# Last tile of a DLRM tower: the order of its layers, four PSUM banks for its first layer, and broadcasts from eight copies

## The chip, the cores and the metric

One core of a Trainium2 chip. The metric is the device time of one execution in microseconds, lower is better; a kernel is run several times and the median is taken.

## What is computed

For 2048 samples, 26 embedding rows of 128 numbers are taken from 26 tables (1000 to 125,000 rows), and with the dense features they make 27 vectors a sample. All products between two of the 27 vectors go, beside the dense features, into a perceptron with layers of 512, 256 and 1.

```python
e = jnp.stack([tbl_0[ids[:, 0]], ..., tbl_25[ids[:, 25]]], axis=1)
sd = jnp.einsum('bfd,bd->bf', e, r_dense_features)
ss = jnp.einsum('bfd,bgd->bfg', e, e)
pairs = ss[:, iu, ju]
z = jnp.concatenate([r_dense_features, sd, pairs], axis=1)
h = jnp.concatenate([z, r_dense_features], axis=1)
h = jnp.maximum(h @ W_top1 + b_top1, 0.0)
h = jnp.maximum(h @ W_top2 + b_top2, 0.0)
y = h @ W_top3
```

Everything is float32 at the borders; the products with tables and weights run on a high and a low part (fp32r), those of the last tile's layers on plain float32.

## The kernel before

The samples are cut into 8 tiles of 256, each in two halves of 128. Every engine has its own program, written out by hand, with semaphores between them; nothing is scheduled by a planner, so an instruction that waits holds up all that stands behind it on its engine or queue.

- **GpSimd** gathers the 16 big tables' rows, one indirect DMA for a table and half of a tile (256 in all, L432), into `rows[0]` and `rows[1]`.
- **SP** broadcasts the ids of the 10 small tables to all partitions, two tables at a time (`load_spread`, L299, 5 a tile, 256 KB each). The first tile's ids come by way of TensorE instead. From the ids VectorE makes one-hot matrices (L905), and TensorE multiplies them with the tables in SBUF (`look_up`, L474 and L476): five looked-up blocks a tile.
- **Turned blocks**: TensorE transposes gathered rows, four tables at a time and four blocks a half (`turn`, L488). Each of the blocks goes to one of four banks `ps_v`, and ScalarE (L721) or VectorE (L919) copies it to `vectors`.
- **Products**: `multiply(t, k, part)` (L505) makes the 27 x 27 products, 64 small matmuls a part, two parts for each of the four batches `k` of a tile, into two banks `ps_g`. ScalarE (L728) copies batches 0 and 2, VectorE (L926) batches 1 and 3. Batches 2 and 3 are the second half of the tile.
- **Regrouping**: products go out to memory and come back in another order (`regroup_out`, `regroup_back`; in the last tile a half at a time with `half_out`, L322, and `half_back`, L333, nine transfers back).
- **Layers** of tile t - 1 run inside tile t: `layer1(t-1, m)` has 12 matmuls (L520, L521, L529, L537), m = 0 to 3, `layer2(t-1, m)` has 12 (L520, L521, L553), m = 0 and 1, `layer3` one (L560, two passes). Their results go by two banks `ps_h` in turn; ScalarE takes them (L749, L750, L753, L755), VectorE makes the low part (L947) and weighs layer 2 (L955, L958).
- **Last tile**: its own layers follow a half at a time, in plain float32: `half_layer1` (one dense matmul, L574, and three with pairs, L578, each two passes), `half_layer2` (L589), `half_layer3` (L595), with `half_layer_out` on ScalarE (L766, L769, L771) and `half_weigh` on VectorE (L968, L971), all by the same two banks `ps_h`.

TensorE's order at the end (L656 on) is: products (1, 1), the four turned blocks of the second half, products (2, 0), layer 1 part 3 of the tile ahead, products (2, 1), (3, 0), (3, 1), both layers 2 of the tile ahead, first part of the first half's layer 1, layer 3 of the tile ahead, the rest of the two halves.

## Time and profile before

| | |
|---|---|
| median of 3 runs | 378.95 us (378.68 to 380.09) |
| the profiled execution, its own time | 380.32 us |
| its span, first to last instruction | 378.5 us |
| TensorE busy | 335.1 us (89%) |
| GpSimd busy | 267.2 us (71%), 256 gathers |
| VectorE busy | 215.1 us (57%) |
| ScalarE busy | 124.6 us (33%) |
| DMA | 46.56 MB, mean 123 GB/s |

GpSimd is busy for about 0.94 us for each gather and needs 0.3 us between two, which isn't counted as busy; the two together make up nearly all of the span up to its last gather. TensorE is busy throughout, with matmuls that overlap, so that its share is not a share of its peak.

### The profile page before, as it was taken

To read this page: it belongs to the slowest core of one execution; us is meant where nothing else is said; L and a number is where in the kernel's file an instruction comes from. 1 tells how busy PE (TensorE), PEld (TensorE's weight loads), DVE (VectorE), ACT (ScalarE), POOL (GpSimd) and SP (SyncE) were. 2 spreads that over 40 slices of the span, in tenths; PEclk is the share of its full clock that TensorE was granted. 3 is DMA by queue.
4 is the path that set the end of the run, shared out by engine and by line. 5 is a ranking of instruction groups with operands and counts; after the bars stand their busy time and mean duration, and the time that the engine had idled before them with its cause. 6 is when DMAs were issued, how large, how long until landed. Compare 5 with 4: busy or idle time off the path is not lost.

```text
span 378.5 us, 14024 instructions
## 1 busy us (share of the span) xinstructions
PE 335.1 (89%) x6260; PEld 313.2 (83%) x6260; DVE 215.1 (57%) x464; ACT 124.6 (33%) x233; POOL 267.2 (71%) x260
## 2 busy tenths in 40 slices
PE   1987677996979997999979999999999989996986
PEld 1876676895879996999869989999999978996875
DVE  3899484853248652694538653893379445852110
ACT  6796201442212341124302343234323332233132
POOL 5777777887777777777777777777777777775000
PEclk9999969998989998799999999999999999999699
DMA  7667494754456413574157523654376326452110
GB/s 254 202 197 230 77 173 109 198 84 117 83 148 143 123 53 80 154 152 111 51 133 174 108 82 85 194 123 91 64 185 149 98 59 172 120 162 90 38 56 0
DMA packets 38614, 46.56 MB, mean 123 GB/s; under 512 B 9738, under 2 KB 32540, under 8 KB 38556
## 3 DMA queue, kind: packets, MB, share of 16 engines
q1 hardware_dynamic: 27329, 28.30, 30.1%
q0 software_dynamic: 8192, 16.79, 16.7%
q8 instruction: 49, 0.80, 0.9%
q10 hardware_dynamic: 3035, 0.59, 0.9%
q14 instruction: 9, 0.07, 0.1%
HBM read 38.57 MB, written 7.09 MB: 121 GB/s over the span
## 4 chain that ended last, share of the span: by engine, by line
PE 46%; POOL 35%; issue 14%; DMA 2%; ACT 2%; POOLq 0%; DVE 0%; SPq 0%; DVEq 0%
POOL rows L432 35%; PE ps_v L474 10%; PE ps_v L476 10%; PE ps_g L505 7%; PE ps_h L520 4%; PE ps_v L488 4%; PE ps_h L521 3%; DMA rows<-in_tbl,idx 1%; PE ps_h L578 1%; PE ps_h L537 1%; PE ps_h L553 1%; PE ps_h L589 1%; DMA rows<-in_small_tables 1%; PE ps_h L574 1%; PE ps_h L560 1%
## 5 line engine op out<-in xcount | busy, mean ns | idle before, releaser
L432 POOL DMA_INDIRECT rows<-in_tbl,idx x256 | 267.0, 1043 | 80.2 <-issue 76.2
L474 PE MATMUL ps_v<-onehot,table_hi 128*128 128x256 f32 x608 | 153.3, 292 | 3.9 <-DVE onehot L905 3.7
L476 PE MATMUL ps_v<-onehot,table_lo 128*128 128x256 f32 x608 | 149.7, 287 | 0.0
L474 PEld LDWEIGHTS ps_v<-onehot,table_hi 128*128 128x128 f32 x608 | 118.9, 196 | 5.5 <-issue 3.4
L476 PEld LDWEIGHTS ps_v<-onehot,table_lo 128*128 128x128 f32 x608 | 119.2, 196 | 0.0
L905 DVE TENSOR_SCALAR onehot<-spread,rown_sb 128x512 fp32r<-128x512 int32 x216 | 96.0, 501 | 13.3 <-PE ps_v L476 10.4
L721 ACT COPY vectors<-ps_v 128x512 f32<-128x512 f32 x70 | 44.2, 648 | 158.2 <-PE ps_v L476 123.4
L505 PE MATMUL ps_g<-vectors 128*32 128x27 f32 x4096 | 57.1, 200 | 18.3 <-issue 17.2
L505 PEld LDWEIGHTS ps_g<-vectors 128*32 128x32 f32 x4096 | 48.4, 116 | 29.0 <-issue 21.3
L905 DVE TENSOR_SCALAR onehot<-staging,rown_sb 128x512 fp32r<-128x512 int32 x96 | 42.4, 497 | 10.5 <-PE ps_v L476 5.3
L947 DVE TENSOR_TENSOR r_lo<-work,r_hi 128x256 fp32r<-128x256 f32 x28 | 11.9, 426 | 59.3 <-ACT r_hi L750 47.8
L488 PE MATMUL ps_v<-eye_sb,rows 128*128 128x128 f32 x256 | 38.8, 286 | 6.0 <-DMA rows<-in_tbl,idx 4.3
L488 PEld LDWEIGHTS ps_v<-eye_sb,rows 128*128 128x128 f32 x256 | 29.2, 144 | 10.3 <-DMA rows<-in_tbl,idx 5.2
L919 DVE COPY vectors<-ps_v 128x512 f32<-128x512 f32 x32 | 21.9, 685 | 14.5 <-PE ps_v L488 14.5
L749 ACT ACTIVATE work<-ps_h,b_sb 128x256 f32<-128x256 f32 x28 | 13.3, 476 | 40.9 <-PE ps_h L537 40.9
L521 PE MATMUL ps_h<-pairs_hi,w_lo 128*128 128x256 f32 x84 | 21.8, 287 | 0.0
L520 PE MATMUL ps_h<-pairs_hi,w_hi 128*128 128x256 f32 x84 | 21.8, 287 | 0.0
L520 PE MATMUL ps_h<-r_hi,w_hi 128*128 128x256 f32 x56 | 17.8, 317 | 0.0
L926 DVE COPY work<-ps_g 128x432 f32<-128x432 f32 x16 | 9.7, 606 | 12.5 <-PE ps_g L505 12.4
L520 PEld LDWEIGHTS ps_h<-pairs_hi,w_hi 128*128 128x128 f32 x84 | 16.3, 194 | 0.0
L521 PEld LDWEIGHTS ps_h<-pairs_hi,w_lo 128*128 128x128 f32 x84 | 16.3, 193 | 0.0
L521 PE MATMUL ps_h<-r_hi,w_lo 128*128 128x256 f32 x56 | 15.8, 282 | 0.0
(75 smaller groups left out, 303.9 us busy)
## 6 DMA issues: line engine op xcount, KB each, us to landing
grams_out<-work SPq DMA_DIRECT2D x7, 864.0 KB, 4.5
spread<-in_looked_ids SPq DMA_DIRECT2D x23, 256.0 KB
rows<-in_tbl,idx POOLq DMA_INDIRECT x256
staging<-in_looked_ids SPq DMA_DIRECT2D x12, 256.0 KB
staging<-in_small_tables SPq DMA_DIRECT2D x5, 512.0 KB, 4.7
work<-in_small_tables SPq DMA_DIRECT2D x3, 512.0 KB
rows<-in_small_tables SPq DMA_DIRECT2D x2, 512.0 KB, 4.1
half_grams_out<-work SPq DMA_DIRECT2D x2, 432.0 KB, 2.7
```

The lines of the kernel that those rows point to most:

```text
L432: nc.gpsimd.indirect_dma_start(rows[u][:, v, :], None, tables[f], bass.IndirectOffsetOnAxis(ap=idx[:, t, u, f:f + 1], axis=0),).then_inc(r ...
L474: nc.tensor.matmul(to, table_hi[:, l, chunk, :], a, start=chunk == 0 and h == 0, stop=False, skip_group_check=True)
L476: last = nc.tensor.matmul(to, table_lo[:, l, chunk, :], a, start=False, stop=chunk == CHUNKS - 1, skip_group_check=True)
L488: last = nc.tensor.transpose(ps_v[number % V_BANKS][:, n * P:(n + 1) * P], rows[u][:, v, :], eye_sb[:])
L505: last = nc.tensor.matmul(ps_g[k % GRAM_BANKS][c * COLUMNS:(c + 1) * COLUMNS, q, 0:VECTORS], vectors[:, first:first + 2 * COLUMNS - 1:2], ...
L520: nc.tensor.matmul(to, w_hi, a_hi, start=first, stop=False)
L521: nc.tensor.matmul(to, w_lo, a_hi, start=False, stop=False)
L721: nc.scalar.copy(to, frm).then_inc(vectors_out[bank], 1)
L749: nc.scalar.activation(r1[:, step % 2, :], frm, ACT.Relu, bias=bias)
L905: last = nc.vector.tensor_scalar(onehot[:, unit % RING, c, :, :], spread_place(unit_number(t, pair)), rown_sb[:, chunk:chunk + 1], None, A ...
L919: nc.vector.tensor_copy(to, frm).then_inc(vectors_out[bank], 1)
L947: nc.vector.tensor_tensor(r1_lo[:, m, :], r1[:, m % 2, :], r1_hi[:, m, :].bitcast(F32), ALU.subtract).then_inc(r1_split, 1)
```

## The change

Four parts.

1. **Order.** On TensorE, in the last tile, layer 1 (part 3), both layers 2 and layer 3 of the tile ahead are put between the turned blocks of the second half; the four parts of products of batches 2 and 3 follow one another behind the last turned block. ScalarE's and VectorE's orders follow this, and SP stores the tile ahead before it sends the second half out.
2. **Banks.** The first layer of the halves uses the four banks `ps_v`, one for each m, with semaphores of its own (`half_layer`, `half_layer_read`). So the four dense matmuls (`half_dense`) stand ahead of the wait for regrouped pairs, and only layers 2 and 3 of the halves still take turns in `ps_h`.
3. **Copies.** SP writes eight copies of the small tables' ids into memory (`ids_copies`), ordered by tile, behind the loads of W1.
4. **Broadcasts** of tiles 2 to 7 wait for the copies and read them: 16 partitions from each copy, 2 KB in one run for a partition, where it was 128 partitions from one place in two runs of 1 KB. Tile 1's broadcasts stay.

```diff
@@ load_spread
-            queue.dma_start(spread_place(n), looked_ids[2 * pair:2 * pair + 2, t * TILE:(t + 1) * TILE]
-                         .partition_broadcast(P)).then_inc(spread_in[n % SPREADS], 16)
+            if t < 2:
+                queue.dma_start(spread_place(n), looked_ids[2 * pair:2 * pair + 2, t * TILE:(t + 1) * TILE]
+                             .partition_broadcast(P)).then_inc(spread_in[n % SPREADS], 16)
+            else:
+                queue.wait_ge(ids_copied, COPIES * 16)
+                runs = ids_copies[:, t, 2 * pair:2 * pair + 2, :].rearrange("r h s -> r (h s)")
+                queue.dma_start(spread_place(n).rearrange("p h s -> p (h s)"),
+                             runs[:, None, :].to_broadcast([COPIES, P // COPIES, 2 * TILE])).then_inc(spread_in[n % SPREADS], 16)
@@ block.sync
+            for r in range(COPIES):
+                sp.dma_start(ids_copies[r], looked_ids.rearrange("l (t s) -> t l s", t=tiles)).then_inc(ids_copied, 16)
...
             half_back(sp, 0, range(len(ROWS)))
+            store(tiles - 2)
             half_out(sp, 1)
             half_back(sp, 1, LAST_BY_SP)
-            store(tiles - 2)
@@ block.tensor
-            def half_layer1(u, m):
-                c = slice(m * P, m * P + P)
-                to, done = half_free(u, m)
+            def half_dense(u, m):
+
                 if (u, m) == (0, 0):
                     pe.wait_ge(last_weights_in, 32)
                     pe.wait_ge(last_summed, 1)
                     pe.wait_ge(x_in[(tiles - 1) % 2], ((tiles - 1) // 2 + 1) * 16)
-                nc.tensor.matmul(to, last_wd[:, c], x[:, (tiles - 1) % 2, u * P:(u + 1) * P], start=True, stop=False)
+                if u > 0:
+                    pe.wait_ge(half_layer_read, (u - 1) * M1 + m + 1)
+                nc.tensor.matmul(ps_v[m][:, 0:P], last_wd[:, m * P:m * P + P], x[:, (tiles - 1) % 2, u * P:(u + 1) * P],
+                                 start=True, stop=False)
+
+            def half_layer1(u, m):
                 if m == 0:
                     pe.wait_ge(half_regrouped[u], MOVES * 16)
                 for k in range(KC):
-                    last = nc.tensor.matmul(to.rearrange("p (c q) -> p c q", c=CGROUPS), last_w1[:, k, c],
-                                            half_pairs[:, u, :, k, :], start=False, stop=k == KC - 1)
-                last.then_inc(done, 1)
+                    last = nc.tensor.matmul(ps_v[m][:, 0:P].rearrange("p (c q) -> p c q", c=CGROUPS),
+                                            last_w1[:, k, m * P:m * P + P], half_pairs[:, u, :, k, :],
+                                            start=False, stop=k == KC - 1)
+                last.then_inc(half_layer, 1)
...
             multiply(t, 1, 1)
-            turn(t, 1, range(GB))
-            multiply(t, 2, 0)
+            turn(t, 1, [0])
             layer1(t - 1, 3)
-            multiply(t, 2, 1)
-            multiply(t, 3, 0)
-            multiply(t, 3, 1)
-            for m in range(M2):
-                layer2(t - 1, m)
-            half_layer1(0, 0)
+            turn(t, 1, [1])
+            layer2(t - 1, 0)
+            turn(t, 1, [2])
+            layer2(t - 1, 1)
             layer3(t - 1)
-            for m in range(1, M1):
-                half_layer1(0, m)
-            for m in range(M2):
-                half_layer2(0, m)
-            half_layer1(1, 0)
-            half_layer3(0)
-            for m in range(1, M1):
-                half_layer1(1, m)
-            for m in range(M2):
-                half_layer2(1, m)
+            turn(t, 1, [3])
+            for k in range(BATCHES // SUBS, BATCHES):
+                multiply(t, k, 0)
+                multiply(t, k, 1)
+            for u in range(SUBS):
+                for m in range(M1):
+                    half_dense(u, m)
+                if u > 0:
+                    half_layer3(u - 1)
+                for m in range(M1):
+                    half_layer1(u, m)
+                for m in range(M2):
+                    half_layer2(u, m)
             half_layer3(1)
@@ block.scalar
+            layer_out(t - 1, 3)
+            layer_out(t - 1, M1)
+            block_out(t, turned_block(1, 2))
+            layer_out(t - 1, M1 + 1)
+            layer_out(t - 1, M1 + M2)
             gram_out(t, 2)
-            layer_out(t - 1, M1)
-            layer_out(t - 1, M1 + 1)
             half_back(act, 1, LAST_BY_ACT)
...
@@ block.vector
             gram_out(t, 1)
+            split_r1(t - 1, M1 - 1)
             block_out(t, turned_block(1, 1))
-            block_out(t, turned_block(1, 3))
-            split_r1(t - 1, M1 - 1)
-            gram_out(t, 3)
             for m in range(M2):
                 weigh(t - 1, m)
+            block_out(t, turned_block(1, 3))
+            gram_out(t, 3)
```

## Rows read from the trace of the kernel before

**Rows 1.** the page: chain that ended last by line; costliest group of instructions

```profile
POOL rows L432 35%; PE ps_v L474 10%; PE ps_v L476 10%; PE ps_g L505 7%; PE ps_h L520 4%; PE ps_v L488 4%; PE ps_h L521 3%; DMA rows<-in_tbl,idx 1%; PE ps_h L578 1%; PE ps_h L537 1%; PE ps_h L553 1%; PE ps_h L589 1%; DMA rows<-in_small_tables 1%; PE ps_h L574 1%; PE ps_h L560 1%
...
L432 POOL DMA_INDIRECT rows<-in_tbl,idx x256 | 267.0, 1043 | 80.2 <-issue 76.2
```

**Rows 2.** timeline of TensorE: start, us, line, output, count, [idle before and releaser]

```profile
306.94 0.66 PE L488 MATMUL ps_v<-eye_sb,rows 128*128 128x128 f32 x4 [1.03 <-DMA rows<-in_tbl,idx]
...
341.95 0.39 PE L520 MATMUL ps_h<-x_hi,wd_hi 128*128 128x256 f32 x1
...
343.58 1.79 PE L505 MATMUL ps_g<-vectors 128*32 128x27 f32 x128
345.30 1.53 PE L488 MATMUL ps_v<-eye_sb,rows 128*128 128x128 f32 x12
349.73 0.66 PE L488 MATMUL ps_v<-eye_sb,rows 128*128 128x128 f32 x4 [2.90 <-DMA rows<-in_tbl,idx]
351.32 1.07 PE L505 MATMUL ps_g<-vectors 128*32 128x27 f32 x64 [0.94 <-issue]
...
355.19 2.55 PE L505 MATMUL ps_g<-vectors 128*32 128x27 f32 x192
357.67 0.39 PE L520 MATMUL ps_h<-r_hi,w_hi 128*128 128x256 f32 x1
...
360.52 0.28 PE L553 MATMUL ps_h<-r_lo,w_hi 128*128 128x256 f32 x1
```

**Rows 3.** timeline of TensorE: layers 1 and 2 of the halves

```profile
365.38 0.39 PE L574 MATMUL ps_h<-x,rows 128*128 128x128 f32 x2
365.61 0.83 PE L578 MATMUL ps_h<-work,staging 128*128 128x128 f32 x6
366.28 2.00 PE L589 MATMUL ps_h<-vectors,rows 128*128 128x128 f32 x16
...
373.33 2.00 PE L589 MATMUL ps_h<-vectors,rows 128*128 128x128 f32 x16
```

**Rows 4.** timeline of VectorE: weighing of layer 2 of the tile ahead

```profile
361.35 0.49 DVE L958 SCALAR_TENSOR_TENSOR work<-work,w_sb 128x256 f32<-128x256 f32 x1 [1.08 <-ACT work L753]
```

**Rows 5.** page, TensorE's timeline, and its windows: us, busy (instructions) per engine, clock, DMA

```profile
PE 335.1 (89%) x6260; PEld 313.2 (83%) x6260; DVE 215.1 (57%) x464; ACT 124.6 (33%) x233; POOL 267.2 (71%) x260
...
q8 instruction: 49, 0.80, 0.9%
...
45.45 1.34 PE L505 MATMUL ps_g<-vectors 128*32 128x27 f32 x97 [2.31 <-issue]
...
65.31 0.69 PE L505 MATMUL ps_g<-vectors 128*32 128x27 f32 x53 [1.43 <-issue]
...
194.41 0.64 PE L505 MATMUL ps_g<-vectors 128*32 128x27 f32 x48 [2.60 <-issue]
...
149.56:194.40 44.84, 41.88 (x757) 39.63 (x757) 25.38 (x55) 12.38 (x24) 34.21 (x34) 0.93 0.48 113
194.40:237.50 43.10, 42.25 (x844) 39.85 (x844) 26.44 (x59) 12.38 (x24) 33.33 (x33) 1.00 0.46 117
```

**Rows 6.** timeline of SP's queue: regrouping of the second half comes back

```profile
360.90 2.04 SPq L333 DMA_DIRECT2D work<-half_grams_out  x6
```

**Rows 7.** windows after the last gather: busy times, then PEclk, DMA share and GB/s

```profile
350.30:357.10 6.80, 5.86 (x221) 5.53 (x224) 1.12 (x2) 1.36 (x3) 0.00 (x0) 0.50 0.14 31
364.00:365.00 1.00, 1.00 (x11) 1.00 (x11) 0.00 (x0) 0.31 (x1) 0.00 (x0) 1.00 0.03 4
```

**Rows 8.** window under a broadcast, and a gather of GpSimd within it

```profile
273.00:274.00 1.00, 1.00 (x24) 0.91 (x20) 0.00 (x0) 0.00 (x0) 0.69 (x2) 1.00 0.87 89
...
273.51 0.94 POOL L432 DMA_INDIRECT rows<-in_tbl,idx  x1 [0.31 <-issue]
```

**Rows 9.** timelines of SP's queue and of VectorE in the first tiles

```profile
44.65 5.80 SPq L380 DMA_DIRECT2D staging<-in_w_pairs  x9
...
61.09 3.25 DVE L905 TENSOR_SCALAR onehot<-spread,rown_sb 128x512 fp32r<-128x512 int32 x8
```

More of the change, by code:

```diff
@@ L93 @@
 SPREADS = 3
+COPIES = 8
 RAW_BANKS = 3
@@ L262, in build_dlrm_tower @@
         last_summed = sem("last_summed")
+        half_layer = sem("half_layer")
+        half_layer_read = sem("half_layer_read")
         pairs_hi_out = sem("pairs_hi_out")
@@ L336, in half_step @@
         def half_step(u, step):
-            return step_number(tiles - 1, u * STEPS + step)
+            return step_number(tiles - 1, u * (M2 + 1) + step - M1)
         def in_half(bank):
@@ L756, in layer_out, with half_layer1_out @@
                 last.then_inc(layer_read[number % 2], 1)
+            def half_layer1_out(u, m):
+                act.wait_ge(half_layer, u * M1 + m + 1)
+                if (u, m) == (0, 0):
+                    act.wait_ge(products, tiles * BATCHES)
+                nc.scalar.activation(last_r1[:, u, m, :], ps_v[m][:, 0:P], ACT.Relu, bias=b1_sb[:, m:m + 1]
+                                     ).then_inc(half_layer_read, 1)
             def half_layer_out(u, step):
@@ L761, in half_layer_out @@
                 frm = in_half(number % 2)
-                if step < M1:
-                    bias = b1_sb[:, step:step + 1]
-                    if (u, step) == (0, 0):
-                        act.wait_ge(products, tiles * BATCHES)
-                    last = nc.scalar.activation(last_r1[:, u, step, :], frm, ACT.Relu, bias=bias)
-                elif step < M1 + M2:
+                if step < M1 + M2:
                     m = step - M1
@@ L855, in _ @@
                 block_out(t, turned_block(1, 0))
+                if t == tiles - 1:
+                    break
                 block_out(t, turned_block(1, 2))
                 layer_out(t - 1, 3)
-                if t == tiles - 1:
-                    break
                 layer_out(t - 1, M1)
@@ L863, in _ @@
             t = tiles - 1
+            layer_out(t - 1, 3)
[3 more added lines that the diff above has]
+            layer_out(t - 1, M1 + M2)
             gram_out(t, 2)
-            layer_out(t - 1, M1)
-            layer_out(t - 1, M1 + 1)
             half_back(act, 1, LAST_BY_ACT)
-            half_layer_out(0, 0)
-            layer_out(t - 1, M1 + M2)
-            for step in range(1, M1):
-                half_layer_out(0, step)
+            for m in range(M1):
+                half_layer1_out(0, m)
             for m in range(M2):
                 half_layer_out(0, M1 + m)
-            half_layer_out(1, 0)
             half_layer_out(0, M1 + M2)
-            for step in range(1, STEPS):
+            for m in range(M1):
+                half_layer1_out(1, m)
+            for step in range(M1, STEPS):
                 half_layer_out(1, step)
```

5 lines of the change are left out of this document (3 added, 2 removed).

## The prediction

> **What bounds the kernel now.** I read the chain that ended last first, then the queue it names, then who waits at the end. The chain gives 35% of the span to GpSimd's gathers; GpSimd issues 256 of them at 1043 ns plus 0.30 us between two, and it has little other idle time (80.2 us in all, 76.2 of it between two issues) [rows 1]. So up to there the kernel is bound by 256 x (1.04 + 0.30) = 344 us of issuing, with TensorE close behind: it waited for gathered rows at 306.94 (1.03 us) and then had no such wait until 349.73 (2.90 us) [rows 2]. The last 31 us belong to TensorE and to round trips through ScalarE, VectorE and DMA: last turned block, four parts of products, layers 2 of the tile ahead, and the two halves of the last tile [rows 2, 3]. The reader is to see in rows 2 that the 2.90 us are idle, while layer 1 (part 3) and both layers 2 of the tile ahead are queued behind them with nothing to wait for but one another.
>
> **What the reordering moves.** Everything ahead of 345.30 stays in order on TensorE. From there I lay out its new queue.
> 1. The turned blocks took 12 transposes in 1.53 us, 0.5 a block; layer 1 at full clock 1.63 (341.95 to 343.58); the two layers 2 began at 357.67, their last matmul at 360.52, so 1.49 each [rows 2]. Three blocks, one layer 1 and two layers 2: 1.5 + 1.63 + 2.98 = 6.1, TensorE is at 351.4. The last rows are there at 349.73, so this work covers the old idle time and overshoots it by 1.7 us.
> 2. Layer 3 now stands ahead of the last turned block and needs layer 2's result by way of ScalarE and VectorE. Before, the last matmul of layer 2 began at 360.52 and, by way of ScalarE, VectorE wrote from 361.35 to 361.84 [rows 2, 4]: 1.36 us from the end of issue to an operand that TensorE can read, with nothing else queued. So layer 3 at 352.8, with 0.4 for itself 353.2. What stands behind this wait is the last turned block and with it all that follows.
> 3. Last turned block, VectorE's copy, first product: 349.73 to 351.32 before, 1.6 [rows 2]. Products start at 354.8, 3.5 us later than before. ScalarE's copy of block 2 now stands behind the results of layer 1 and of the first layer 2, and VectorE's weighing ahead of the last block's copy; their inputs come in that same order, each piece is about half a microsecond [rows 4] and all are done before layer 3, so I cost them at nothing. The cover is the wait of step 2; without it each would cost its 0.5.
> 4. Four parts of products follow one another. 128 matmuls took 1.72 (343.58 to 345.30), a part is 0.86, four are 3.4: 358.2 without a stop. Before, the last three ended at 357.67, behind a layer 1 at half clock.
> 5. **The stop in the products.** TensorE reads its instructions in pieces: 12,520 matmuls and weight loads against 49 pieces are 256 to a piece [rows 5]. A part is 128 of them in 0.86 us, far faster than any other stage. In the trace TensorE stops in the midst of products for no releaser, for 2.60 us at 194.41; the stop before that is 757 pairs back, which is 1514 instructions and the waits that are instructions of their own, or six pieces. The two places where four parts follow one another today are in the first tile, and both stop: 97 matmuls before the end of 256 for 2.31 us, and 53 before it for 1.43 [rows 5]. The change makes a third such place. Counting on by 256 with the waits, I find the new tail's stop some 14 instructions before the end of the fourth part. Today's tail has only three parts in a row and the same place falls into layer 2. I price it between 0 and 2.60 and take 1.9, the middle of the two like cases: products end at 360.1. If it falls just behind them instead, the products end at 358.2 but TensorE still stands until 360.1, which costs nearly the same, as below.
> The Trainium skill ("Runtime: NRT & Kernel Launch", Instruction fetch mechanics) says that blocks of 256 instructions are refilled ahead and that this is hidden by the pace of dispatch. By that rule the stop would be nothing, which is the first rival below; for products the trace disagrees, with the stops just named.
> 6. Second half's round trip. Before: products done at 357.67, VectorE's copy and the way out, the way back issued from 360.90 on, DMA share down to 0.03 in 364 to 365 [rows 2, 6, 7]. That is 7.3 us from products to operands, so 367.4. Meanwhile TensorE does the first half: dense parts 0.22 each and layer-1 parts 0.67 each (0.89 together, 365.38 to 366.28), layer 2 1.85 (2.00 less the last matmul's own length), the dense parts of the second half, layer 3 with a short wait 0.5: 0.9 + 2.7 + 1.85 + 0.9 + 0.5 = 6.8, free at 366.9 [rows 3]. The transfer is late by 0.5; the first layer of the second half starts at 367.4.
> 7. Then 4 x 0.67 = 2.7, layer 2 1.85, and from its end the same tail as before, 373.33 + 1.85 to 378.5 = 3.3 [rows 3]. End at 375.3. If the stop falls behind the products, the transfer is there at 365.5 and TensorE at 366.9 rules: 374.8.
> The four banks save the waits between the half layers and ScalarE, so none is in the sum. SP now waits for layer 3's result ahead of sending the second half out; with layer 3 at 352.8 and the half at 360.8 that is covered by 7 us, and bare it would cost that result's half microsecond.
> 8. **Clock.** After the idle 2.90 the granted clock was 0.50 from 350.3 to 357 [rows 7], that is 1.2 GHz for about 7 us; layer 1 took 2.87 (351.32 + 1.0 to 355.19, where the products go on) in place of 1.63. The new queue has shorter stops (1.4, 1.1, then 1.9), and a stop of 2.60 at 194.41 left the clock at 1.00 [rows 5]. Bounds: 0, and half of a first half at the slow rate (3.4 of work x 0.76 = 2.6 less the 0.5 of slack, 2.1). I take 0.4.
> Sum: 375.7, against 378.5 before.
>
> **What the broadcasts change.** 30 of 35 broadcasts (tiles 2 to 7) read eight copies. Today one holds the DMA engines at a share of 0.87 while only 89 GB/s move [rows 8]; it should get shorter. Who would gain? GpSimd no: a gather in that stretch takes 0.94, its usual least [rows 8]. VectorE no: its one-hots of the tile wait for TensorE. TensorE: its stops in steady tiles could shrink, but the chain shows GpSimd as the bound and TensorE waiting for rows again at 306.94 [rows 2, 5]; that gives back only the 1.03 spent there or nothing. The copies add eight issues to SP's queue behind the nine weight loads, which took 5.80 us from 44.65 on, so about 5 us more. Two broadcasts of tile 1 and then the regrouping of the first tile are queued behind them: the first broadcast goes from 50.5 to about 56 and is used at 61.09 [rows 9], so some 5 us of slack swallow it; bare, it would cost them. Their 0.64 MB at the mean of 123 GB/s on the page are 5.2 us of transfers beside gathers: bounds 0 and 5.2 us on GpSimd. Nearest is the broadcast of rows 8, under which gathers keep their pace, so I take 0. The new wait of SP for the copies stands ahead of the broadcasts of tile 2, over 15 us later, and costs nothing.
>
> The profiled execution took 380.32 at a span of 378.5; the median of the runs is 378.95. A span of 375.7 is 2.8 less: 376.2.
>
> **Rivals.**
> - No stop in the products (nothing waits for an instruction piece): products end at 358.2, the transfer at 365.5, end at 373.4, minus 5.1, so 373.9. For it: three parts in a row pass without a stop today from 355.19 on [rows 2]. Against it: both runs of four stop.
> - The steady tiles get shorter too: faster broadcasts and fewer long gathers (mean 1043 against 940 ns, 26 us in all) pull the gathers forward by 1 to 4 us: 372 to 375. Against: gathers at their least under a broadcast [rows 8].
> - No net change: the copies hold GpSimd up by 1.3 to 3.4 of their 5.2 us, and it has no slack: 377.5 to 379.6.
> - Slower: TensorE stays at 1.2 GHz from the stop on. Half layers then take 1.76 times as long (2.87 / 1.63): 6.8 + 4.5 us become 19.9, from 360.1 to 380.0, and the end is at 383.3, by the median 383.8. It costs 0.43 of each microsecond at 1.2 GHz, so it decides for slower from about 12 us on; the stretch in rows 7 is about 7.
>
> **How the numbers follow.** Forecast 0.55, no stop 0.17, shorter tiles 0.10, no net change 0.12, slower 0.06. Within the forecast, stop and clock at their bounds give 374.5 to 378, so a quarter of it lies above 377.05. Differences under 0.5% (1.9 us) can't be told from none. Faster 0.68, same 0.25, slower 0.07. The range reaches from the middle of the shorter tiles to the long end of no net change, 372.5 to 379.6.
>
> **What would show it.** Right: TensorE without a stop from 345 to about 351, then idle over 1 us ahead of layer 3 (L560's new line) with rows long landed; a gap of 1.4 to 2.6 us for no releaser near the end of the fourth part; regrouping of the second half some 2 us later than before (out at about 360.8); broadcasts' high DMA share gone after tile 1 with GpSimd's mean unchanged near 1043. Wrong: four parts in 3.4 us without a gap; last gather issued earlier than 346 or later than 349; a granted clock near 0.5 in the half layers.

## The result, and the profile after

The changed kernel takes 381.25 us (median of 20 runs, 377.32 to 384.41) beside 378.16 us of the kernel before (20 runs on the same chip, 374.99 to 381.35). The ratio is 1.0084, 95% interval 1.0062 to 1.0105: slower by 0.8%, where 376.2 us had been forecast. The profiled execution took 382.31 us at a span of 380.5 us.

From the page of the changed kernel (lines of parts 2, 4 and 5), to be held against [rows 1, 5]:

```profile
DMA packets 35239, 47.22 MB, mean 124 GB/s; under 512 B 9562, under 2 KB 25324, under 8 KB 35180
...
POOL 41%; PE 38%; issue 16%; DMA 3%; ACT 0%; DVE 0%; POOLq 0%
...
L447 POOL DMA_INDIRECT rows<-in_tbl,idx x256 | 266.6, 1041 | 80.2 <-issue 77.7
...
L520 PE MATMUL ps_g<-vectors 128*32 128x27 f32 x4096 | 56.0, 199 | 14.4 <-issue 13.1
...
L503 PE MATMUL ps_v<-eye_sb,rows 128*128 128x128 f32 x256 | 40.3, 288 | 12.2 <-DMA rows<-in_tbl,idx 10.5
```

The last two groups on the page of the kernel before:

```profile
L505 PE MATMUL ps_g<-vectors 128*32 128x27 f32 x4096 | 57.1, 200 | 18.3 <-issue 17.2
...
L488 PE MATMUL ps_v<-eye_sb,rows 128*128 128x128 f32 x256 | 38.8, 286 | 6.0 <-DMA rows<-in_tbl,idx 4.3
```

GpSimd's 256 gathers are what they were, 1041 ns in the mean beside 1043 (0.94 us is what a short one takes), and the last of them starts at 346.27, before at 346.71. TensorE waits for gathered rows longer (10.5 us in all, before 4.3) and stands in products without a releaser less (13.1 us, before 17.2). The same two go together in the experiments below: 9.6 us of stops and 10.0 of waits for rows with the new broadcasts alone (e2), 23.7 us of stops and no wait for rows with the old ones (e1). So the new broadcasts did spare TensorE some time, and GpSimd's pace took it back.

TensorE's timeline from layer 3 of the tile ahead to the end, for [rows 2, 3]:

```profile
353.80 0.59 PE L575 MATMUL ps_h<-work,ones 128*1 128x256 f32 x2 [1.18 <-DVE work L981]
354.32 0.65 PE L503 MATMUL ps_v<-eye_sb,rows 128*128 128x128 f32 x4
355.92 1.25 PE L520 MATMUL ps_g<-vectors 128*32 128x27 f32 x121 [0.94 <-issue]
359.57 1.33 PE L520 MATMUL ps_g<-vectors 128*32 128x27 f32 x128 [2.40 <-issue]
363.02 0.33 PE L520 MATMUL ps_g<-vectors 128*32 128x27 f32 x7 [2.12 <-issue]
363.28 2.08 PE L590 MATMUL ps_v<-x,rows 128*128 128x128 f32 x8
365.15 4.29 PE L597 MATMUL ps_v<-work,staging 128*128 128x128 f32 x24
369.27 2.00 PE L608 MATMUL ps_h<-vectors,rows 128*128 128x128 f32 x16
371.11 1.06 PE L590 MATMUL ps_v<-x,rows 128*128 128x128 f32 x8
372.21 0.38 PE L614 MATMUL ps_h<-vectors,ones 128*1 128x128 f32 x2
372.52 2.94 PE L597 MATMUL ps_v<-work,staging 128*128 128x128 f32 x24
...
378.24 0.38 PE L614 MATMUL ps_h<-vectors,ones 128*1 128x128 f32 x2 [0.94 <-DVE vectors L994]
```

The four parts of products take 7.4 us, from 355.92 to 363.28. Two waits inside, 2.40 and 2.12 us, have no releaser. The second stands 7 matmuls before the end, where one had been forecast; the first stands 128 matmuls ahead of it. The dense matmuls and layer 1 of the first half then last 6.0 us (363.28 to 369.27), those of the second half 3.9 (1.1 and 2.8). The window over most of this, for [rows 7] (busy times, granted clock, DMA share, GB/s), has the reason:

```profile
361.30:368.20 6.90, 5.17 (x30) 5.12 (x31) 0.61 (x1) 0.00 (x0) 0.00 (x0) 0.51 0.17 68
```

The granted clock is 0.51, the level of 1.2 GHz, for 6.9 us. It fell within the second stop. ScalarE's queue and its first activation behind the products:

```profile
367.14 1.40 ACTq L346 DMA_DIRECT2D work<-half_grams_out  x3
368.64 1.21 ACT L781 ACTIVATE vectors<-ps_v,b_sb 128x128 f32<-128x128 f32 x4 [8.22 <-PE ps_v L597]
```

ScalarE first waits for the second half's write (`half_back`), and only then takes the first half's layer 1. Here TensorE was slower still, so this hid; the experiments bring it out. From the first turned block of the second half to the end the tail takes 33.7 us (346.78 to 380.5), before 33.2 (345.30 to 378.5). It lost 4.1 up to the products' end and won 3.6 behind it. That is 0.5 us in the tail, of 2.0 between the two spans (3.1 between the medians); the other 1.5 us lie ahead of it.

### The profile page after: what moved, and what is told of

It is laid out like the page before. It is cut to its first block, busy times and chain, and to the rows that moved or that the text cites. A ratio compares the mean times of both kernels' runs of the same rounds, so it can differ in the third digit from the quotient of the medians.

```text
span 380.5 us, 14061 instructions
## 1 busy us (share of the span) xinstructions
PE 335.0 (88%) x6260; PEld 313.6 (82%) x6260; DVE 214.6 (56%) x464; ACT 124.5 (33%) x233; POOL 266.8 (70%) x260
## 3 DMA queue, kind: packets, MB, share of 16 engines
q1 hardware_dynamic: 23953, 28.95, 25.8%
## 4 chain that ended last, share of the span: by engine, by line
POOL 41%; PE 38%; issue 16%; DMA 3%; ACT 0%; DVE 0%; POOLq 0%
POOL rows L447 41%; PE ps_v L489 8%; PE ps_v L491 8%; PE ps_g L520 5%; PE ps_h L535 3%; PE ps_v L503 3%; DMA rows<-in_tbl,idx 3%; PE ps_h L536 2%; PE ps_v L597 2%; PE ps_h L568 1%; PE ps_h L608 1%; PE ps_h L552 1%; PE ps_v L590 1%; PE ps_h L575 1%; DMA idx<-in_ids 1%
## 5 line engine op out<-in xcount | busy, mean ns | idle before, releaser
L447 POOL DMA_INDIRECT rows<-in_tbl,idx x256 | 266.6, 1041 | 80.2 <-issue 77.7
L489 PE MATMUL ps_v<-onehot,table_hi 128*128 128x256 f32 x608 | 150.1, 288 | 3.7 <-DVE onehot L928 3.5
L491 PE MATMUL ps_v<-onehot,table_lo 128*128 128x256 f32 x608 | 146.5, 282 | 0.0
L489 PEld LDWEIGHTS ps_v<-onehot,table_hi 128*128 128x128 f32 x608 | 116.6, 192 | 5.0 <-issue 2.9
L491 PEld LDWEIGHTS ps_v<-onehot,table_lo 128*128 128x128 f32 x608 | 116.5, 192 | 0.0
L520 PE MATMUL ps_g<-vectors 128*32 128x27 f32 x4096 | 56.0, 199 | 14.4 <-issue 13.1
L503 PE MATMUL ps_v<-eye_sb,rows 128*128 128x128 f32 x256 | 40.3, 288 | 12.2 <-DMA rows<-in_tbl,idx 10.5
L568 PE MATMUL ps_h<-r_lo,w_hi 128*128 128x256 f32 x56 | 16.0, 286 | 0.0
```

The lines of the kernel that those rows point to most:

```text
L447: nc.gpsimd.indirect_dma_start(rows[u][:, v, :], None, tables[f], bass.IndirectOffsetOnAxis(ap=idx[:, t, u, f:f + 1], axis=0),).then_inc(r ...
L489: nc.tensor.matmul(to, table_hi[:, l, chunk, :], a, start=chunk == 0 and h == 0, stop=False, skip_group_check=True)
L491: last = nc.tensor.matmul(to, table_lo[:, l, chunk, :], a, start=False, stop=chunk == CHUNKS - 1, skip_group_check=True)
L503: last = nc.tensor.transpose(ps_v[number % V_BANKS][:, n * P:(n + 1) * P], rows[u][:, v, :], eye_sb[:])
L520: last = nc.tensor.matmul(ps_g[k % GRAM_BANKS][c * COLUMNS:(c + 1) * COLUMNS, q, 0:VECTORS], vectors[:, first:first + 2 * COLUMNS - 1:2], ...
L568: last = nc.tensor.matmul(to, w2_hi[:, k, c], r1_lo[:, k, :], start=False, stop=k == M1 - 1)
```

## The experiments

Each kernel was timed beside the kernel before on its own chip, so ratios are compared, not medians across chips. "Tail" is the time from the first turned block of the second half to the end of the span; it leaves out what happened earlier in the one execution profiled. That block starts at 341.46 in e2 and at 347.79 in e1, and not for their edits alone: e2's gathers took 1031 ns in the mean, those of the kernel before 1043, which is 3.1 us over 256. The tail too differs between executions, by how long the clock is at 1.2 GHz (6.9 us in the changed kernel, 13.6 in e14, whose products are in the same places). "Shifted" kernels have extra small matmuls at the start that move all later instructions.

### Which part of the change makes it slower: e1 and e2

```diff
e1: the changed kernel, without copies and with the old broadcasts
-            for r in range(COPIES):
-                sp.dma_start(ids_copies[r], ...)
-            if t < 2:
+            if True:
e2: the kernel before, with the copies and with the new broadcasts
```

> The change without its copies: broadcasts read the one place as before, the last tile is that of the change. If the last tile's order is the cause (four parts of products in a row outrun the instruction pieces), the two stops in the products (2.40 and 2.12 us in the changed kernel) are still there and it is slower than before by about 0.5 to 1%. If the copies and the new broadcasts are the cause, the tail's gain is left over and it is faster than before by 1 to 2%.

> The kernel before with only the copies and the broadcasts that read them. If GpSimd's gathers bound all tiles, this is within 0.5% of before; TensorE's stops in the products of the steady tiles get shorter and its waits for gathered rows longer by as much. If the copies or broadcasts on fewer DMA engines hold something up, it is slower by 0.5% or more.

e1: 380.63 us, ratio 1.0047 (1.0014 to 1.0080). e2: 379.16 us, ratio 1.0034 (1.0002 to 1.0067). The two sum to 0.81%, the change's 0.84%. The tail's order costs by itself, with the same two stops (2.41 and 2.08 us) and a tail of 34.1 us. Copies and new broadcasts, priced at nothing, cost 0.3% or nearly nothing. e2's tail is that of before (33.5 us) and has no stop. The waits for rows in the whole of e2 are 10.0 us, 3.17 of them in its tail.

### Are the stops instruction pieces: e3

```diff
             for pair in range(SPREADS):
                 spread_ids(pair)
+                if pair == 1:
+                    for _ in range(24):
+                        nc.tensor.matmul(ps_v[3][:, 0:P], pick[:, 0:1].to_broadcast([NL, P]), ids_row[:, 0:P],
+                                         start=True, stop=True)
```

> The changed kernel with 24 matmuls more on TensorE (48 instructions) in an idle time of the first 10 us, which nobody reads. It shifts the places where the next instruction piece begins by 48 instructions. If the stops in the products are waits for instruction pieces, the first stop (2.40 us, after 121 matmuls) shrinks to under 0.6 us because its piece is asked for ahead of the wait before the products, its place moves to about 97 matmuls, the second stays at 1.4 to 2.2 and moves to some 225; the time falls by about 2 us against the changed kernel. If the stops have another cause (data, semaphores, the banks), they stay after 121 and 249 matmuls and the time too.

381.73 us, ratio 1.0075 (1.0039 to 1.0111). The last products on TensorE's timeline:

```profile
354.38 1.05 PE L520 MATMUL ps_g<-vectors 128*32 128x27 f32 x97 [0.94 <-issue]
357.92 1.93 PE L520 MATMUL ps_g<-vectors 128*32 128x27 f32 x128 [2.49 <-issue]
361.92 0.65 PE L520 MATMUL ps_g<-vectors 128*32 128x27 f32 x31 [2.08 <-issue]
```

24 matmuls early in the program move both stops forward by 24 matmuls (121 to 97, and 7 to 31 left), so the place is a matter of counting instructions. In the trace's transfers of the instruction queue, the piece that is missing at 357.92 starts to come in at 355.48 and takes 0.92 us; in the changed kernel it starts at 356.95, takes 1.32 us, and TensorE goes on at 359.57. Both times it starts 1.0 to 1.1 us behind the first product, and not during the wait ahead of it; from this I take it that it was not asked for before. Its border stands 194 instructions behind the first product here, 242 in the changed kernel. The request itself isn't in the trace. That the first stop would shrink and the time fall by 2 us was wrong.

### A shift that takes one stop away: e6 and e9

```diff
e6: 80 matmuls of 128 x 8 in the place of e3's 24;  e9: 48 matmuls of 32 x 8
+                    for _ in range(48):
+                        nc.tensor.matmul(ps_v[3][0:32, 0:8], pick[:, 0:1].to_broadcast([NL, 32]), ids_row[:, 0:8],
+                                         start=True, stop=True)
```

> The changed kernel with 80 small matmuls (8 columns, into a bank that is overwritten later, no part of the result) early in the program, so that all that follows stands 160 instructions later. The stops of e3 moved with the count of instructions (193 in each 256); here the piece's start that stood 242 instructions after the products' start stands 82 after it, and its request falls ahead of the wait before them, behind which it was stuck in the changed kernel and in e3. Theory (a piece of 256 instructions is asked for when TensorE's sequencer is 193 or fewer instructions ahead of its start, and is usable about 3.4 us after that): no stop after 41 matmuls, one stop of about 2.4 us after 169 matmuls, products take about 5.1 us in place of 7.2: 2.1 us less, 379.2 beside 381.3. Rival (two stops whatever the place, as they come from the density of small matmuls): stops after 41 and 169 matmuls of 2.1 to 2.5 us, no gain, 381.3. Rival (what the stops cost is hidden behind the second half's round trip): products end sooner, time the same.

> e6 without its side cost. There the 80 early matmuls took 17 us in place of 4 and put TensorE late from the start of the program (last turned block's first matmul 349.2 in place of 346.8), so its time says little, though its tail did as expected: one stop of 1.9 us, 30.3 us from the turned blocks to the end in place of 33.7. Now 48 matmuls of 32 by 8 (no part of the result) move everything by 96 instructions: the first piece's start stands 146 instructions after the products' start and is asked for 47 ahead of it, the second stands 402 after it. Theory (pieces of 256 instructions; the stops are what the changed kernel lost): one stop of 2 to 2.4 us after about 201 matmuls in place of two, the tail 30.5 to 31.5 us in place of 33.7; 378.5 beside 381.3, no slower than the kernel before. Rival (the tail's gain is taken up elsewhere): 381.3. Rival (place doesn't matter): two stops, tail 33.7.

e6: 383.05 us, ratio 1.0154 (1.0106 to 1.0202): a miss in time. Its 80 matmuls took about 17 us, and TensorE was late from there on. Its tail was 30.3 us with one stop, after 169 matmuls, as counted. e9, without that side cost, 378.76 us, ratio 1.0017 (0.9987 to 1.0047), tail 31.3 us:

```profile
355.50 1.97 PE L520 MATMUL ps_g<-vectors 128*32 128x27 f32 x201 [0.94 <-issue]
359.38 0.70 PE L520 MATMUL ps_g<-vectors 128*32 128x27 f32 x55 [1.92 <-issue]
360.01 1.16 PE L590 MATMUL ps_v<-x,rows 128*128 128x128 f32 x8
361.01 2.84 PE L597 MATMUL ps_v<-work,staging 128*128 128x128 f32 x24
365.79 2.07 PE L608 MATMUL ps_h<-vectors,rows 128*128 128x128 f32 x16 [1.94 <-ACT vectors L785]
```

One stop of two is gone, the other stands after 201 matmuls as counted. Layer 1 of the first half is back at 2.84 us: with one stop TensorE kept its clock, 1.00 from 269.2 us to the end. 0.67% of the time is won by moving instructions and nothing else, and what is left of the change's loss can't be told from none. It isn't turned into a gain: 1.94 us of it went to ScalarE, which is now later than TensorE.

### The same shift on the kernel before: e7, e10, and e13 with the new broadcasts

```diff
e7: the kernel before with 80 matmuls of 128 x 8;  e10: with 80 of 32 x 8
e13: e2 with 80 matmuls of 32 x 8
```

> The kernel before, with the same 80 small matmuls early in the program, so that all that follows stands 160 instructions later. It has no stop in its last products: the two pieces that it needs are asked for during the layers between them. Now the request for a piece falls 71 instructions after the start of the three parts in a row and its start 264 after it. Theory (instruction pieces): a stop of about 2.1 us appears after about 132 of the 192 matmuls, and the products end that much later; everything behind them waits for the second half's round trip, so the time is about 2 us longer: 380.1 beside 378.2. Rival (stops come from the changed order itself, in banks or buffers, and not from where the pieces fall): no stop, 378.2. The 80 matmuls themselves lie where TensorE waits for data at the start of the program (5 to 10 us).

> e7 without its side cost: the kernel before, moved by 160 instructions with 80 matmuls of 32 by 8 (no part of the result). In e7 the 80 wider matmuls took 17 us, TensorE was late all through (last turned block 363.0 in place of 345.3), and the stop in the three parts was 1.1 us, not 2.1. Theory: in the last products a stop of 1 to 2.1 us appears where the kernel before has none, and the time is 1 to 2 us longer than before (379.2 to 380.2 beside 378.2), if the early matmuls now take under 5 us; the stops of the earlier tiles change places too and are absorbed there by the wait for table rows. Rival: as before, 378.2, if the tail's stop is hidden or absent. If it is far slower again (over 385), then it isn't the early matmuls that delay TensorE but the places of the stops in the earlier tiles.

> e2 (the kernel before with the eight copies and the broadcasts that read them) moved by 160 instructions with the same 80 small matmuls as e10. e10 was 9 us slower than the kernel before: its stops summed to 26 us, PE waited for table rows only 1.7 us, and the last turned blocks started at 355.0 in place of 345.3; e12, moved in the same way but with the new broadcasts, had 13 us of stops and kept its 374. Theory A (with the new broadcasts TensorE runs ahead of GpSimd's gathers, so that a stop only takes the place of a wait for rows): under 15 us of stops, last turned blocks at about 346, time 378 to 381. Theory B (it was the changed order of the tail that absorbed the shift in e12): as e10, 386.

e7: 393.93 us, ratio 1.0368 (1.0296 to 1.0440), with a stop of 0.88 us after 132 of the 192 matmuls. e10: 386.57 us, ratio 1.0244 (1.0209 to 1.0280), a miss: 379.2 to 380.2 us had been expected. Its early matmuls took 4.42 us in place of e7's 17, and two thirds of e7's loss are still there, so the early matmuls were the smaller part of it. The stop is where it was counted, but only 0.57 us long:

```profile
360.24 1.39 PE L505 MATMUL ps_g<-vectors 128*32 128x27 f32 x132
362.21 0.74 PE L505 MATMUL ps_g<-vectors 128*32 128x27 f32 x60 [0.57 <-issue]
```

The tail is 28.7 us, shorter than before's 33.2, as TensorE no longer waits for rows in it (2.90 us before) and its clock stays at 1.00. The 9 us come from the tiles ahead: the last turned blocks start at 355.0 in place of 345.3. The products' group of e10's page and its turned blocks' group:

```profile
L505 PE MATMUL ps_g<-vectors 128*32 128x27 f32 x4096 | 56.2, 198 | 28.1 <-issue 26.2
...
L488 PE MATMUL ps_v<-eye_sb,rows 128*128 128x128 f32 x256 | 38.0, 284 | 1.7 <-ACT vectors L725 1.7
```

The page of the kernel before has 17.2 us for the first. So there are 9 us more of stops, and no wait for rows is left to absorb them. e13, moved in the same way, with the new broadcasts: 379.60 us, ratio 1.0038 (1.0007 to 1.0069).

```profile
L516 PE MATMUL ps_g<-vectors 128*32 128x27 f32 x4096 | 57.1, 200 | 16.2 <-issue 15.2
...
L499 PE MATMUL ps_v<-eye_sb,rows 128*128 128x128 f32 x256 | 39.3, 287 | 10.4 <-DMA rows<-in_tbl,idx 8.8
```

So it is the broadcasts, not the tail's order, that let e12 (below) bear a shift: the stops sum to 15.2 us and TensorE still runs ahead of the gathers. Why there are fewer and shorter stops with them isn't settled; the one of 2.60 us at 194.41 [rows 5] is 0.41 us in the changed kernel and 0.30 in e2.

### Parting the products, and ScalarE's queue: e4, e5, e14

```diff
e4, on TensorE (ScalarE and VectorE ordered to match)
-            turn(t, 1, [1])
+            turn(t, 1, [1, 2])
             layer2(t - 1, 0)
-            turn(t, 1, [2])
+            turn(t, 1, [3])
             layer2(t - 1, 1)
+            multiply(t, 2, 0)
+            multiply(t, 2, 1)
             layer3(t - 1)
-            turn(t, 1, [3])
-            for k in range(BATCHES // SUBS, BATCHES):
-                multiply(t, k, 0)
-                multiply(t, k, 1)
+            for m in range(M1):
+                half_dense(0, m)
+            multiply(t, 3, 0)
+            multiply(t, 3, 1)
             for u in range(SUBS):
                 for m in range(M1):
-                    half_dense(u, m)
+                    if u > 0:
+                        half_dense(u, m)
...
e5 = e4, and e14 = the changed kernel, with, on ScalarE
-            half_back(act, 1, LAST_BY_ACT)
             for m in range(M1):
                 half_layer1_out(0, m)
+            half_back(act, 1, LAST_BY_ACT)
```

> The changed kernel with other work between the parts of products: both layers 2 ahead of them around the last turned block, layer 3 and the first half's four dense matmuls between batch 2 and batch 3. If instruction pieces are the cause, the stops shrink to under 1 us in sum, layer 3's wait of 1.2 us is hidden, the products end about 4 us earlier than in the changed kernel and the time is 1 to 1.5% below before. If the waits only move elsewhere, it is within 0.5% of the changed kernel.

> The parted order of e4 (the last four product parts in two pairs, with layer 3 and four dense matmuls between), and ScalarE's half_back of the second half stands behind the four half_layer1_out(0, m). In e4 TensorE waited 3.25 us for ScalarE's first activation (364.87), because that activation was queued behind half_back, which waits for the second half's write at 362.86. Theory (the wait was ScalarE's queue, and only part of it was on the path): the 3.25 us gap goes, TensorE ends the first half at about 363.6, and the second half's layer 1 is then bound by its own round trip, which in the kernel before ended 4.5 us after SyncE issued half_back (360.90 to 365.38): 362.9 + 4.5 = 367.4 in place of 368.18. Gain 0.8 us: span about 375.4, 377.3 beside 378.1. Rival (TensorE's own work bounds it, not the queue or the transfer): all of the 3.25 us is gained, span 373. Rival (nothing on the path): 378.1.

> The changed kernel with one edit: ScalarE's half_back of the second half behind the four half_layer1_out(0, m), the edit by which e5 differs from e4. Theory: in the changed kernel TensorE comes to the first half's layer 2 only at 369.27, as its two stops and its clock of 1.2 GHz held it, while ScalarE's first activation at 368.64 was late by the queue but not by much more: 0.3 to 0.8 us gained, 380.7 beside 381.3. Rival (ScalarE's queue alone made the change slow): 2 to 3 us gained, 378.5. Rival: nothing.

e4: 378.14 us, ratio 0.9969 (0.9924 to 1.0015), tail 31.15 us. The products start 6.2 us after the first turned block in place of 9.1 and stop 1.97 and 1.00 us, and the clock stays at 1.00. I had expected under 1 us of stops in sum and 1 to 1.5% less than before: both missed, though the ratio is 1.15% under the changed kernel's. Then (TensorE, and ScalarE's queue):

```profile
364.87 2.06 PE L608 MATMUL ps_h<-vectors,rows 128*128 128x128 f32 x16 [3.25 <-ACT vectors L784]
```

```profile
362.86 1.39 ACTq L346 DMA_DIRECT2D work<-half_grams_out  x3
364.35 1.14 ACT L784 ACTIVATE vectors<-ps_v,b_sb 128x128 f32<-128x128 f32 x4 [8.75 <-issue]
```

e5 puts the four activations first: 373.01 us, ratio 0.9896 (0.9846 to 0.9945), tail 27.3 us. TensorE behind the products:

```profile
354.84 2.95 PE L597 MATMUL ps_v<-work,staging 128*128 128x128 f32 x24
357.62 2.00 PE L608 MATMUL ps_h<-vectors,rows 128*128 128x128 f32 x16
359.46 1.06 PE L590 MATMUL ps_v<-x,rows 128*128 128x128 f32 x8
361.30 0.38 PE L614 MATMUL ps_h<-vectors,ones 128*1 128x128 f32 x2 [0.78 <-DVE vectors L997]
362.03 2.95 PE L597 MATMUL ps_v<-work,staging 128*128 128x128 f32 x24 [0.36 <-DMA work<-half_grams_out]
```

The 3.25 us are gone and the transfer ends last, by 0.36 us. From the products' end to the end of the span it is 15.2 us beside e4's 17.5. I had expected 0.8 of this gain, with 4.5 us for the way back; from SP's issue at 358.56 to 362.03 it took 3.5. The other 1.5 us of the tail lie ahead: the first piece began to come in before the products started (348.27 against 349.38), so only one stop of 1.00 was left. TensorE's instructions are the same in e4, where that piece began 0.65 us behind the products' start. ScalarE's edit stands behind all this, so this part isn't its doing, and the count of instructions alone doesn't say when a piece comes. The intervals of e4 and e5 overlap a little (0.9924 to 1.0015, 0.9846 to 0.9945); the gap that went is seen in the profiles.

e14: 379.38 us, ratio 1.0035 (1.0005 to 1.0064). That is 0.49% or 1.9 us less than the changed kernel, between the 0.3 to 0.8 us of my theory and the 2 to 3 of the rival, and the intervals of 1.0084 and 1.0035 just touch. Its profile shows no gain in the tail (34.8 us, stops of 1.98 and 2.08, ScalarE following TensorE with waits under 1 us), but in that execution the clock was at 1.2 GHz for twice as long:

```profile
354.40:368.00 13.60, 9.54 (x267) 9.23 (x254) 0.61 (x1) 1.33 (x4) 0.00 (x0) 0.50 0.12 39
```

So what the edit gains in the changed kernel stays open.

### The chain ahead of the last turned block: e15

```diff
e15, on TensorE, against the changed kernel (ScalarE and VectorE ordered to match)
-            turn(t, 1, [1])
+            turn(t, 1, [1, 2])
             layer2(t - 1, 0)
-            turn(t, 1, [2])
+            turn(t, 1, [3])
             layer2(t - 1, 1)
-            layer3(t - 1)
-            turn(t, 1, [3])
             for k in range(BATCHES // SUBS, BATCHES):
                 multiply(t, k, 0)
                 multiply(t, k, 1)
+            layer3(t - 1)
```

> The changed kernel with the last turned block ahead of layer2(t - 1, 1), and layer3(t - 1) behind the products; the four parts stay in a row and half_back stays. It tells the price of the chain that the changed kernel has ahead of its last turned block (layer 2, ScalarE, VectorE's weighing, layer 3) from the price of the stops. Theory: the products start 6.1 us after the first turned block in place of 9.1, both stops stay (2 to 2.4 us each, after 123 and 251 matmuls), the products end 3 us sooner and the end follows by 2.5 to 3: 378.5 beside 381.3. Rival (the stops grow by what the start gains, as the piece's request comes at a fixed time): the products end within 0.5 us of the changed kernel's, 381.

376.61 us, ratio 0.9981 (0.9951 to 1.0011), tail 31.5 us:

```profile
352.62 1.29 PE L520 MATMUL ps_g<-vectors 128*32 128x27 f32 x123
355.70 1.34 PE L520 MATMUL ps_g<-vectors 128*32 128x27 f32 x128 [1.80 <-issue]
359.43 0.32 PE L520 MATMUL ps_g<-vectors 128*32 128x27 f32 x5 [2.38 <-issue]
```

The products start 6.2 us after the first turned block at 346.41, both stops stay (1.80 and 2.38 us), and the time falls by 1.0%, 3.9 us; the tail of the profiled execution is 2.2 us shorter. Keeping the second layer 2 and layer 3 out of the last turned block's way is worth as much as a stop, which was 0.67% and 2.4 us of tail in e9.

### The parted order again, moved and with the old broadcasts: e8, e11, e12

```diff
e8: e5 with 80 early matmuls of 128 x 8;  e12: with 80 of 32 x 8
e11: e5 with the old broadcasts and no copies
```

> e5 with the 80 early matmuls. In e4 the parted products had stops of 1.97 and 1.00 us. Shifted by 160 instructions the first piece's start stands 86 after the products' start and is asked for ahead of the wait; the second is asked for 149 instructions (0.8 us) in and usable at 0.8 + 3.4 = 4.2 us, while layer 3, the dense matmuls and 168 product matmuls take 3.4 us. Theory: one stop of about 0.8 us, products end 2.1 us sooner than in e5, and with them the second half's round trip and the end: span about 373.3, 375.2 beside 377.3 of e5 and 378.2 of the kernel before, the fastest of all. Rival (the end is bound by TensorE's layers of the first half, not by the products' end): no more than 0.5 us less than e5.

> e5 (parted products, ScalarE's half_back behind the first half's four activations) with the broadcasts of the kernel before and without the eight copies. Theory: copies and broadcasts are worth 0.3% either way (e2 beside the kernel before: 1.0034), so 373 to 374. Rival (the broadcasts from eight copies help once TensorE's tail no longer sets the end, through the shorter descriptors of queue 1): over 2 us slower than e5, 375 or more. Rival (the copies cost): over 1 us faster than e5, 372 or less.

> e5 moved by 160 instructions with the 80 small matmuls (32 by 8) at a low cost. In e8 the tail was 26.5 us in place of 27.3 of e5, with one stop of 0.9 us, but TensorE came late. Theory: tail 26.5 us, 372.2 beside 373.0. Rival (the shift puts stops into places of the earlier tiles where TensorE is the bound): 375 or more, as e8's 380 in part came from that. Either way no other order of work is changed, so what it shows is how much of a time hangs on where pieces fall.

e8: 380.18 us, ratio 1.0062 (1.0023 to 1.0101), late through its early matmuls as e6; tail 26.5 us. e12: 374.08 us, ratio 0.9904 (0.9874 to 0.9933), tail 25.6 us, its one stop down to 0.24 us:

```profile
355.96 0.47 PE L520 MATMUL ps_g<-vectors 128*32 128x27 f32 x32
356.67 1.04 PE L520 MATMUL ps_g<-vectors 128*32 128x27 f32 x96 [0.24 <-issue]
```

The tail is 1.8 us shorter than e5's and the time is the same, so the shift gave back ahead of the tail what it won in it. e11: ratio 0.9877 (0.9831 to 0.9924), but its six runs lie between 370.8 and 377.5 us and the ratio rests on the lower three; the median of all, 375.72, is 0.5% under that of the kernel before. It doesn't tell the broadcasts' worth. e5 and e12 are each 1% faster than the kernel before.

## Why the prediction was wrong

Forecast span 375.7, measured 380.5. Step by step from the timelines: TensorE came to the turned blocks 1.5 us later; the products started 0.4 us sooner after that than summed (9.1 against 9.5); they took 2.1 us more (7.4 against 5.3: 2.6 more of stops, 0.5 less of matmuls); behind them it took 1.6 us more (17.2 against 15.6). That is the 4.8.

- **Steps 1 to 3** held. Layer 3 waited 1.18 us. The sum has 1.36, counted from the end of issue; the rows it names, 360.52 to 361.84, give 1.32 from the start of the last matmul. The products started 9.1 us after the first turned block. What the sum didn't ask was whether this chain had to be there: e15 without it is 1.0% faster.
- **Step 5 failed: the number of stops.** I carried over one stop from the first tile and counted 256 on to find its place, which was right to the matmul. But two piece borders lie within 512 instructions, and I passed over the first, as four like parts in the first tile had shown one stop only. Stops came to 4.5 us in place of 1.9. e3, e6, e9, e10 and e15 place them by counting, each time to the matmul. In e12 the stop stands after 160 product matmuls where e5's stands after 240, just the 80 by which it was moved; I had counted 168. e9 shows the price: one stop less moves the ratio from 1.0084 to 1.0017.
- **Step 8 was mis-sized, it seems for the same reason.** 0.4 us for the clock; with two stops of over 2 us the granted clock was 0.51 over the first half, whose dense matmuls and layer 1 took 6.0 in place of 3.6 us. By the sum the transfer's 0.5 us of slack takes a part, 1.9 remain. All five kernels with two stops in the four parts in a row took 4.0 to 4.8 us for that layer 1 (the changed kernel, e1, e3, e14, e15), those with one stop (e6, e9) 2.84, and the parted ones, with shorter stops or other work between two, 2.9 (e4, e5, e8, e11, e12). Of the range of 0 to 2.1 that I had set, it came out near the top.
- **Step 6**: the transfer was to be late by 0.5 us; in the changed kernel TensorE was, by its clock. Where TensorE was in time (e5), the transfer did set the second half, as forecast. ScalarE's `half_back`, which stands ahead of the first half's activations, was missing from the sum: hidden in the changed kernel, 3.25 us in e4, 1.94 in e9.
- **Step 7** held: 8.0 us from the second half's layer 1 to the end (7.9).
- **Broadcasts** at nothing: e2 says 0.3%, e13 0.4%, both barely apart from none. GpSimd's mean is unchanged, as forecast. Queue 1 of the page, with the broadcasts among its transfers, holds the DMA engines less (25.8% of their time, before 30.1). One term was wrong: the copies stand ahead of tile 1's broadcast in SP's queue, for [rows 9], and the 5 us of slack that were to swallow them were not there. SP's queue and VectorE in the changed kernel:

```profile
45.14 6.24 SPq L393 DMA_DIRECT2D staging<-in_w_pairs  x9
51.42 5.65 SPq L395 DMA_DIRECT2D ids_copies<-in_looked_ids  x8
57.12 0.46 SPq L307 DMA_DIRECT2D spread<-in_looked_ids  x1
...
67.55 3.30 DVE L928 TENSOR_SCALAR onehot<-spread,rown_sb 128x512 fp32r<-128x512 int32 x8 [5.36 <-DMA spread<-in_looked_ids]
...
97.96 0.88 DVE L928 TENSOR_SCALAR onehot<-spread,rown_sb 128x512 fp32r<-128x512 int32 x2
```

VectorE waited 5.36 us for that broadcast (5.09 in e2) and made these one-hots 6.5 us later than before (61.09). In e1, without copies, they start at 62.12 without a wait. But this isn't what is lost in the end: the one-hots at 97.96 started at 98.01 before, and in the traces of before, after, e1 and e2 GpSimd doesn't idle for over 0.6 us between any two gathers. What the 0.3% are stays open; the next point has a candidate.
- **The first turned block's 1.5 us.** With the new broadcasts TensorE runs ahead of the gathers and waits for rows longer: for the last tile's 2.16 us at 307.12, before 1.03 at 306.94. Within that wait its clock fell. The same window in the changed kernel and, below it, in the kernel before:

```profile
306.70:310.10 3.40, 2.98 (x14) 2.98 (x15) 0.69 (x1) 0.00 (x0) 2.48 (x4) 0.50 0.19 47
...
306.70:310.10 3.40, 3.17 (x82) 2.91 (x83) 0.86 (x2) 0.84 (x2) 2.61 (x3) 1.00 0.21 58
```

By the forecast's 0.43 of each microsecond at 1.2 GHz, the 3.0 us from the wait's end on cost 1.3, an estimate; from there to the first turned block it took 39.7 us, before 38.4, which is 1.3 more. It doesn't come in every execution: the profiles of e3, e14 and e15 have it, those of e2, e4, e5 and e9 don't. It fits a small loss by the broadcasts, but was not tried by itself.
- **The rivals**: slower came true, but by another mechanism in part. I had put slower at the clock alone, deciding from 12 us at 1.2 GHz; in the tail it was 6.9 us, and the second stop did much of the rest. The rival without stops named the other extreme; e9 and e12 show how far a tail falls when a stop goes. Shorter tiles and a GpSimd held up by the copies did not come: its last gather starts 0.4 us earlier than before.

## What to carry to other kernels

Where small matmuls follow one another in hundreds, count instructions: every border between pieces of 256 within such a run is a likely stop (0.24 to 2.49 us in the last tiles here), and all borders are to be counted, not the one that is seen elsewhere. Put slower work between the runs (layers with wide matmuls; the two stops were 4.5 us in the changed kernel and 3.0 in e4) and nothing that depends on a round trip ahead of the last block. When a stop is removed, look at the engine that was late behind it: here a DMA issue on ScalarE's queue, whose wait held four ready activations.

## What the runs showed of the hardware that was not expected

- In e3 and in the changed kernel a piece did not begin to come in while TensorE stood at a wait 194 and 242 instructions ahead of its border. In e5 one began 1.1 us ahead of the first product, 263 instructions ahead of its border with the waits counted, though e4, with the same instructions, got it later. What decides it stays open. From the first product to a usable piece it took 3.5 to 3.7 us (355.92 to 359.57; 354.38 to 357.92), while 128 weight loads and 128 matmuls of products pass in 1.33 us, 5.2 ns an instruction. The Trainium skill ("Runtime: NRT & Kernel Launch", Instruction fetch mechanics) says that the buffer is refilled in blocks of 256 instructions, which fits. The same section of the Trainium skill gives TensorE room for 2048 instructions and says that dispatch is slower than the fill. In these traces no piece begins to come in more than some 290 instructions ahead of its border, and for these products the runs show the opposite of the second.
- 160 instructions put at the start cost the kernel before 2.4% and e2, the same kernel with the new broadcasts, 0.04% (1.0038 against 1.0034): where the borders fall can outweigh the change under study.
- The clock was 0.50 for 3.4 us from within a wait of 2.16 us (307.12), and 0.51 for 6.9 us from within the second of two stops of 2.40 and 2.12 us. With one order of TensorE's work the last such stretch differs: 6.9 us in the changed kernel, 10.3 in e3, 13.6 in e14.
- Of the extra early matmuls, 80 of 32 x 8 took 4.42 us, 55 ns each, and 24 of 128 x 128 took 5.21 us, 217 ns each; 80 of 128 x 8 took about 17 us, the same 0.21 each. In these three the columns of weights set the time, not those of data.
